# A two-layer vision tower: head maps on GpSimd, the first loads in halves, token tiles between the turnings

**Profiler page.** One profiled execution on the slowest core, in us unless ns is written; L12 is line 12 of the kernel. 1 busy time (PEld: TensorE's weight loads), 2 busy tenths in 40 slices (PEclk: granted clock), 3 DMA queues, 4 the chain that ended last, 5 costly groups with the idle time before them and its releaser, 6 DMA issues.

```text
span 544.9 us, 10542 instructions
## 1 busy us (share of the span) xinstructions
PE 465.7 (85%) x3776; PEld 442.5 (81%) x3776; DVE 342.3 (63%) x1011; ACT 274.7 (50%) x624; POOL 268.8 (49%) x335
## 2 busy tenths in 40 slices
PE   2858877979797979688898889779999999999993
PEld 2847866979696969587897779779999989899992
DVE  4776347444746574558765788489965687564541
ACT  4324545374557544674467477566347444444331
POOL 0425543243536323476585579975664247334341
PEclk9969878588889898889799899999999999999998
DMA  8800010500020005000302227001300030003000
GB/s 343 346 1 1 1 40 0 145 2 0 1 92 0 1 2 192 0 2 1 90 2 82 81 93 223 0 2 55 102 18 1 1 104 10 7 2 102 18 2 17
DMA packets 21637, 29.75 MB, mean 55 GB/s; under 512 B 7264, under 2 KB 17320, under 8 KB 21072
## 3 DMA queue, kind: packets, MB, share of 16 engines
q1 hardware_dynamic: 21584, 29.07, 16.1%
HBM read 28.07 MB, written 0.99 MB: 53 GB/s over the span
## 4 chain that ended last, share of the span: by engine, by line
PE 53%; DVE 21%; ACT 12%; issue 8%; POOL 3%; DMA 1%; DVEq 0%; POOLq 0%; ACTq 0%
PE banks L222 20%; ACT xn L287 4%; PE banks L657 4%; PE banks L633 2%; DVE z_raw L1701 2%; PE banks L1914 2%; PE banks L1910 2%; PE banks L1912 2%; PE banks L1915 2%; PE banks L1911 2%; PE banks L1814 2%; DVE score_max_recip L543 2%; PE banks L2052 1%; PE banks L2053 1%; PE banks L2054 1%
## 5 line engine op out<-in xcount | busy, mean ns | idle before, releaser
L1086 POOL TENSOR_TENSOR z<-z_raw,zh 128x296 fp32r<-128x296 f32 x136 | 111.7, 822 | 184.5 <-ACT zh L1280 184.2
L1280 ACT ACTIVATE zh<-z_raw 128x296 fp32r<-128x296 f32 x136 | 60.6, 445 | 68.1 <-DVE z_raw L1701 67.1
L1688 DVE TENSOR_TENSOR z_raw<-gates,banks 128x296 f32<-128x296 f32 (+1 forms) x88 | 40.3, 458 | 43.0 <-PE banks L222 34.6
L1275 ACT ACTIVATE banks<-banks 128x296 f32<-128x296 f32 x72 | 29.0, 403 | 50.6 <-PE banks L222 50.5
L222 PE MATMUL banks<-xh,gate_up_high 128*128 128x296 f32 x144 | 46.5, 323 | 3.1 <-DVE z_raw L1701 1.6
L222 PE MATMUL banks<-xh,big 128*128 128x296 f32 x128 | 36.5, 370 | 13.6 <-DVE z_raw L1701 13.5
L1272 ACT ACTIVATE banks<-banks,pack 128x296 f32<-128x296 f32 x64 | 30.6, 478 | 27.2 <-PE banks L222 27.1
L222 PE MATMUL banks<-xr,gate_up_low 128*128 128x296 f32 x144 | 43.1, 300 | 0.0
L222 PE MATMUL banks<-xl,gate_up_high 128*128 128x296 f32 x144 | 43.1, 300 | 0.0
L222 PE MATMUL banks<-xr,gate_up_high 128*128 128x296 f32 x144 | 43.1, 299 | 0.0
L222 PE MATMUL banks<-xh,gate_up_low 128*128 128x296 f32 x144 | 43.0, 298 | 0.0
(11 more groups left out here) (268 smaller groups left out, 1544.9 us busy)
## 6 DMA issues: line engine op xcount, KB each, us to landing
gates<-gate_rows_of_chunks SPq DMA_DIRECT2D x68, 148.0 KB, 3.7
gate_up_low_raw<-in_w_ffn SPq DMA_DIRECT2D x9, 512.0 KB, 4.7
big_raw<-in_w_ffn SPq DMA_DIRECT2D x3, 1024.0 KB, 14.6
big_raw<-in_patches SPq DMA_DIRECT2D x3, 888.0 KB, 10.8
down_low_raw<-in_w_ffn SPq DMA_DIRECT2D x9, 128.0 KB, 4.5
mid_raw<-in_w_att SPq DMA_DIRECT2D x1, 1152.0 KB, 7.5
mid_raw<-in_patches SPq DMA_DIRECT2D x1, 888.0 KB, 4.8
out<-h SPq DMA_DIRECT2D x4, 222.0 KB
```

The costliest lines, as they stand in the source:

```text
L1086: pool.tensor_tensor(zl[:, s % RING1], zg[:, s % RING1], zh[:, s % RING1].bitcast(F32), ALU.subtract).then_inc(low_done, 1)
L1275: act.activation(gate_bank(s), gate_bank(s), ACT.Silu).then_inc(activated, 1)
L1280: act.activation(zh[:, s % RING1], zg[:, s % RING1], ACT.Copy).then_inc(high_done, 1)
L1688: dve.tensor_tensor(z[q:q + n], gates[e][q:q + n], banks[q:q + n, UP, 0:NT], ALU.mult).then_inc(times_up_done, 2 * n // 128)
```

**Starting point.**

| | us |
|---|---|
| median of three runs | 550.48 |
| the three runs | 550.48, 550.69, 545.26 |
| profiled execution: its own time | 546.7 |
| profiled execution: span | 544.9 |
| TensorE matmuls busy in the span | 465.7 (85%) |
| VectorE busy | 342.3 (63%) |
| ScalarE busy | 274.7 (50%) |
| GpSimd busy | 268.8 (49%) |
| TensorE busy from 20 to 32 us | 5.09 of 12 |

**Task.**

```python
def _L0_tok_ref(contactMap, W_proj, b_proj, cls_token, pos_embedding):
    patches = extract_patches(contactMap, PATCH)
    enc = jnp.einsum('bnd,dh->bnh', patches, W_proj) + b_proj
    ...
    enc = jnp.concatenate([cls, enc], axis=1)
    return enc + pos_embedding

def _L0_attn_ref(hidden_states, basis_w, core, head_residual, value_w, value_b):
    ...
    latent = jnp.einsum('bnh,rh->bnr', hidden_states, basis_w)
    centered = head_residual - jnp.mean(head_residual, axis=0, keepdims=True)
    head_mats = core[None, :, :] / float(nh) + centered
    scores = jnp.einsum('bnr,hrs,bms->bhnm', latent, head_mats, latent)
    scores = scores / math.sqrt(float(r))
    probs = jax.nn.softmax(scores, axis=-1)
    ...

h = _L0_tok_ref(x, ...)
h = h + _L0_attn_ref(_layernorm(h, axis=-1), ...)
h = h + _L0_ffn_ref(_layernorm(h, axis=-1), ...)
h = h + _L1_attn_ref(_layernorm(h, axis=-1), ...)
h = h + _L1_ffn_ref(_layernorm(h, axis=-1), ...)
```

**Patch.** The seven VectorE steps that make the head maps become seven GpSimd steps, one ScalarE copy (`mh`) and one VectorE step (`ml`). The mean over the heads is summed by halving additions on GpSimd instead of one reduction. The first chunk's patches and the token weights are loaded, rounded and split in two halves (three of six slices each). The low part of the second chunk's patches stands ahead of the sum of the position rows. The token tiles `tok(2, 0)` and `tok(2, 1)` move on TensorE from behind the latents to behind the first and the second turning, and the additions that empty the second chunk's banks move on VectorE ahead of the steps that they stood behind.

```diff
@@ -452,9 +452,16 @@
 
 
     setup, const_in = sem("setup_vec"), sem("const_in")
+    def x_half(k):
+        return slice(KP // 2 * NT * k, KP // 2 * NT * (k + 1))
+
+    def w_half(k):
+        return slice(SZ_TOK // 2 * k, SZ_TOK // 2 * (k + 1))
+
     x_in = [sem("patches%d_in" % n) for n in range(NC)]
-    x_hi, x_lo, x_lo0 = sem("patches_high"), sem("patches_low"), sem("first_patches_low")
-    tokw_in, tokw_hi, tokw_lo = sem("tok_weights_in"), sem("tok_weights_high"), sem("tok_weights_low")
+    x_hi, x_lo = sem("patches_high"), sem("patches_low")
+    first_in, first_hi, first_lo = sem("first_half_in"), sem("first_halves_high"), sem("first_halves_low")
+    maps = sem("head_maps")
     attw_in, attw_hi, attw_lo = sem("att0_weights_in"), sem("att0_weights_high"), sem("att0_weights_low")
     f0_in = [sem("ffn0_weights%d_in" % k) for k in range(4)]
     f0_hi, f0_lo = sem("ffn0_weights_high"), sem("ffn0_weights_low")
@@ -926,8 +933,10 @@
             def patches(n):
                 sp.dma_start(x_raw[n], a["patches"][128 * n:128 * n + 128, :]).then_inc(x_in[n], 16)
 
-            patches(0)
-            sp.dma_start(wtok_raw[:, SZ_TOK:], a["w_tok"]).then_inc(tokw_in, 16)
+            for k, landed in ((0, first_in), (1, x_in[0])):
+                m, w = x_half(k), w_half(k)
+                sp.dma_start(x_raw[0][:, m], a["patches"][0:128, m]).then_inc(landed, 16)
+                sp.dma_start(wtok_raw[:, SZ_TOK:][:, w], a["w_tok"][:, w]).then_inc(landed, 16)
             patches(1)
             sp.dma_start(pack[:], a["pack"]).then_inc(const_in, 16)
             sp.dma_start(hrt, a["hrt"][:, 0:NH * RK].rearrange("q (h r) -> q h r", h=NH)).then_inc(const_in, 16)
@@ -1003,6 +1012,24 @@
 
         @block.gpsimd
         def _(pool):
+            def head_maps(pool):
+                flat = uh[:].rearrange("q a b c -> q (a b c)")
+                part = flat[:, 992:992 + 4 * RK]
+                pool.wait_ge(const_in, N_CONST)
+                pool.tensor_tensor(part, flat[:, 0:4 * RK], flat[:, 4 * RK:8 * RK], ALU.add).then_inc(maps, 1)
+                pool.wait_ge(maps, 1)
+                pool.tensor_tensor(part, part, flat[:, 8 * RK:12 * RK], ALU.add).then_inc(maps, 1)
+                pool.wait_ge(maps, 2)
+                pool.tensor_tensor(part[:, 0:2 * RK], part[:, 0:2 * RK], part[:, 2 * RK:4 * RK], ALU.add).then_inc(maps, 1)
+                pool.wait_ge(maps, 3)
+                pool.tensor_tensor(hset[:, 1, :], part[:, 0:RK], part[:, RK:2 * RK], ALU.add).then_inc(maps, 1)
+                pool.wait_ge(maps, 4)
+                pool.tensor_tensor(hset[:, 2, :], hset[:, 0, :], hset[:, 1, :], ALU.subtract).then_inc(maps, 1)
+                pool.wait_ge(maps, 5)
+                pool.tensor_scalar(hset[:, 1, :], hset[:, 2, :], 1.0 / NH, 0.0, ALU.mult, ALU.add).then_inc(maps, 1)
+                pool.wait_ge(maps, 6)
+                pool.tensor_tensor(hrt, hrt, hset[:, 1, :].unsqueeze(1).to_broadcast([128, NH, RK]), ALU.add).then_inc(maps, 1)
+
             def patches_low(n):
                 pool.wait_ge(x_hi, n + 1)
                 pool.tensor_tensor(x_low[n], x_raw[n], x_high[n % 3][:].bitcast(F32), ALU.subtract).then_inc(x_lo, 1)
@@ -1013,6 +1040,7 @@
                 pool.tensor_tensor(big0_l[:, m], big0_raw[:, SZ_FFN0:2 * SZ_FFN0][:, m], big0_h[:, m].bitcast(F32),
                                    ALU.subtract).then_inc(f0_lo, 1)
 
+            head_maps(pool)
             norm_pool(pool, n_early(0))
             patches_low(2)
             value_bias_pool(pool, 0)
@@ -1157,15 +1185,17 @@
                     act.wait_ge(tok_done.sem, tok_done.at(min(k + 1, 2), 2))
                 act.activation(big0_h[:, m], big0_raw[:, SZ_FFN0:2 * SZ_FFN0][:, m], ACT.Copy).then_inc(f0_hi, 1)
 
-            patches_high(0)
-            act.wait_ge(tokw_in, 16)
-            for k in range(2):
-                m = slice(SZ_TOK // 2 * k, SZ_TOK // 2 * (k + 1))
-                act.activation(wt_h[:, m], wtok_raw[:, SZ_TOK:][:, m], ACT.Copy).then_inc(tokw_hi, 1)
+            for k, landed in ((0, first_in), (1, x_in[0])):
+                m, w = x_half(k), w_half(k)
+                act.wait_ge(landed, 32)
+                act.activation(x_high[0][:, m], x_raw[0][:, m], ACT.Copy).then_inc((first_hi, x_hi)[k], 1)
+                act.activation(wt_h[:, w], wtok_raw[:, SZ_TOK:][:, w], ACT.Copy).then_inc(first_hi, 1)
             patches_high(1)
             act.wait_ge(attw_in, 16)
             act.activation(w0h, watt_raw[:, SZ_ATT0:], ACT.Copy).then_inc(attw_hi, 1)
             patches_high(2)
+            act.wait_ge(maps, 7)
+            act.activation(mh[:], hrt.rearrange("q h r -> q (h r)"), ACT.Copy, scale=RK ** -0.5).then_inc(maps, 1)
             norm_act(act, n_early(0), 0, xn1)
             turned_act(act, n_early(0), None, T_BANK)
             rest_act(act, n_early(0), None, T_BANK)
@@ -1387,16 +1417,19 @@
             dve.memset(gx[:], 0.0).then_inc(setup, 1)
             dve.memset(lbd, 0.0).then_inc(setup, 1)
             dve.memset(pts[:], 0.0).then_inc(probs_zero, 1)
-            dve.wait_ge(x_hi, 1)
-            dve.tensor_tensor(x_low[0], x_raw[0], x_high[0][:].bitcast(F32), ALU.subtract).then_inc(x_lo0, 1)
             for k in range(2):
-                m = slice(SZ_TOK // 2 * k, SZ_TOK // 2 * (k + 1))
-                dve.wait_ge(tokw_hi, k + 1)
-                dve.tensor_tensor(wt_l[:, m], wtok_raw[:, SZ_TOK:][:, m], wt_h[:, m].bitcast(F32), ALU.subtract).then_inc(tokw_lo, 1)
+                m, w = x_half(k), w_half(k)
+                if k:
+                    dve.wait_ge(x_hi, 1)
+                else:
+                    dve.wait_ge(first_hi, 1)
+                dve.tensor_tensor(x_low[0][:, m], x_raw[0][:, m], x_high[0][:, m].bitcast(F32), ALU.subtract).then_inc(first_lo, 1)
+                dve.wait_ge(first_hi, 2 + k)
+                dve.tensor_tensor(wt_l[:, w], wtok_raw[:, SZ_TOK:][:, w], wt_h[:, w].bitcast(F32), ALU.subtract).then_inc(first_lo, 1)
+            dve.wait_ge(x_hi, 2)
+            dve.tensor_tensor(x_low[1], x_raw[1], x_high[1][:].bitcast(F32), ALU.subtract).then_inc(first_lo, 1)
             dve.wait_ge(const_in, N_CONST)
             dve.tensor_tensor(row["pos"], row["pos"], row["bproj"], ALU.add).then_inc(setup, 1)
-            dve.wait_ge(x_hi, 2)
-            dve.tensor_tensor(x_low[1], x_raw[1], x_high[1][:].bitcast(F32), ALU.subtract).then_inc(x_lo0, 1)
 
             def tok_add(n, i):
 
@@ -1419,31 +1452,20 @@
             dve.wait_ge(h0_done.sem, h0_done.at(0, 2))
             plain(dve)
             stats_of(n_early(0), 0)
-            dve.tensor_reduce(hset[:, 1, :], hrt.rearrange("p h r -> p r h"), X, ALU.add).then_inc(setup, 1)
-            dve.wait_ge(setup, 5)
-            dve.tensor_tensor(hset[:, 2, :], hset[:, 0, :], hset[:, 1, :], ALU.subtract).then_inc(setup, 1)
-            dve.wait_ge(setup, 6)
-            dve.tensor_scalar(hset[:, 1, :], hset[:, 2, :], 1.0 / NH, None, ALU.mult).then_inc(setup, 1)
-            dve.wait_ge(setup, 7)
-            dve.tensor_tensor(hrt, hrt, hset[:, 1, :].unsqueeze(1).to_broadcast([128, NH, RK]), ALU.add).then_inc(setup, 1)
-            dve.wait_ge(setup, 8)
-            dve.tensor_scalar(hrt, hrt, RK ** -0.5, None, ALU.mult).then_inc(setup, 1)
-            dve.wait_ge(setup, 9)
-            flat = hrt.rearrange("q h r -> q (h r)")
-            dve.tensor_copy(mh[:], flat).then_inc(setup, 1)
-            dve.wait_ge(setup, 10)
-            dve.tensor_tensor(ml[:], flat, mh[:].bitcast(F32), ALU.subtract).then_inc(setup, 1)
+            tok_add(1, 0)
+            dve.wait_ge(maps, 8)
+            dve.scalar_tensor_tensor(ml[:], hrt.rearrange("q h r -> q (h r)"), RK ** -0.5, mh[:].bitcast(F32),
+                                     ALU.mult, ALU.subtract).then_inc(maps, 1)
             dve.wait_ge(attw_hi, 1)
             dve.tensor_tensor(w0l, watt_raw[:, SZ_ATT0:], w0h.bitcast(F32), ALU.subtract).then_inc(attw_lo, 1)
             turned_dve(dve, n_early(0), None, T_BANK)
+            tok_add(1, 1)
             rest_dve(dve, n_early(0), None, T_BANK)
             for b in range(2):
                 dve.tensor_copy(vmask[:, 6 * b:6 * b + 6].rearrange("q (j s) -> q j s", s=2),
                                 const[0:VR, C_VM:C_VM + GH].unsqueeze(2).to_broadcast([VR, GH, 2])).then_inc(sum_cols, 1)
             repeat(dve, 0, 1)
             repeat(dve, 0, 2)
-            for i in range(2):
-                tok_add(1, i)
             latents_dve(dve, 0)
             dve.wait_ge(sum_cols, 2)
             for p in range(NP):
@@ -2039,16 +2061,19 @@
             def tok(n, p):
 
                 out = banks[0:RT, p // 2, D * (p % 2):D * (p % 2) + D]
-                if p == 0:
+                if p == 0 and n:
                     pe.wait_ge(x_hi, n + 1)
-                    pe.wait_ge(x_lo if n >= 2 else x_lo0, n - 1 if n >= 2 else n + 1)
+                    if n == 1:
+                        pe.wait_ge(first_lo, 5)
```

(10 more changed lines are left out.)

**Outcome.** Run time went down by 0.54%.

| | before | after |
|---|---|---|
| median of 20 runs, us | 547.41 | 545.26 |
| lowest to highest, us | 545.26 to 550.9 | 541.93 to 547.71 |
| profiled execution, us | 546.7 | 543.18 |
| its span, us | 544.9 | 541.4 |
| TensorE busy from 20 to 32 us | 5.09 of 12 | 9.10 of 12 |

The ratio is 0.9946, with a 95% interval of 0.9923 to 0.9968: the change makes the kernel about 3 us faster (547.41 x 0.0054 = 2.96), where 540 us and some 9 us had been predicted. The two profiled executions differ by 3.5 us, about the measured gain.

The account below looks back on a forecast made before the run. The prediction took TensorE to wait for preparation, VectorE's head maps and 36 token matmuls before the score chain. An earlier chain, less 1 us for statistics, left about 9: 550.48 - 9, somewhat less, gives 540 us, range 534 to 546.

Parts of the forecast that it names:

- the two token tiles go into TensorE's idle time: Third chunk's token matmuls, filling 36 to 40 us, move ahead into idle TensorE time, taking 4.00 us off the path.
- near 30 to 31 us: Start of the score chain, behind third chunk's low part, tiles, rest-turning and latents; claimed instead of 40.02 us.
- The halves at the start: First patches and token weights: halving both preparations saves roughly (1.69 + 2.01)/2, less some overlap: 2 us.
- The low part of the third chunk: Needed by the moved token tiles; a 4.00 us operation put at about 20.5 to 24.5 us.
- near the first statistics: Head maps on GpSimd, begun at 13.03 us and taking about 5 with handoffs, end there and delay the norm little.
- A VectorE operation is again held by GpSimd: Strongest way to slower: maps hold VectorE, norm starts 4 us late, ending at 556 us; slower by over 1%: 0.04.
- VectorE's statistics return about 1 us: In the score chain: statistics stand ahead of VectorE's share and cost about 1 us, leaving about 9 us gain.
- What follows is an ordered chain, and I expect it to keep the gain: After the score chain, TensorE's ordered work keeps the gain of about 9 us to the end.

Follow-up runs that it names:

- the late added matmuls alone: The whole change plus only the last 23 of 72 unread matmuls, before the second value tile and first two turnings of the probabilities; 543.06 us, ratio 0.989.
- The two partial sets of added matmuls: The whole change plus only the first 49 unread matmuls (up to and inside the score chain), 543.51 us; or only the last 23, 543.06 us.

**Why the prediction was wrong.**

**The direction was right; the size of the gain was not.** The forecast was 540 us (534 to 546), by a sum that took about 9 us from 550.48; the gain is 2.96 us, to a median of 545.26. That 545.26 still lies below 546 is luck: the 550.48 was the median of three runs, and over 20 runs the kernel before has 547.41; the same gain taken from 550.48 would have ended at 547.5.

**Main cause.** Taking the head maps off VectorE is worth more than the whole change shows: with the maps on GpSimd alone (and the additions of the second chunk earlier) the kernel took 540.33 us, ratio 0.9861 (0.9787 to 0.9934). By the start of the expert work that run is 9.2 us ahead of the kernel before (95.58 us against 104.79), about what the forecast expected (over the whole kernel its ratio makes 7.6 us), and the whole change is 1.5 us ahead (103.28). Moving the two token tiles ahead of the latents, one in front of the second turning and one behind it, which the prediction counted as a saving, leaves TensorE waiting and then idle in pieces, its granted clock falls to half, and a large part of the gain is lost again. Adding 72 useless matmuls to the whole change in those idle places kept the clock at 1.00 from 24 to 60 us and brought the time to 538.71 us, ratio 0.9851 against 0.9946. With only the tiles put back behind the latents the kernel took 542.04 us, ratio 0.9893, so the move costs about 2.9 us of the 5.9 that this kernel gains. The intervals of this run and of the whole change (0.9854 to 0.9932 and 0.9923 to 0.9968) still touch, so for the move alone the stronger evidence is the trace: the first maximum of the scores at 39.77 us with the tiles put back, at 41.57 with them moved, and the start of the expert work at 99.79 and 103.28.

**The step "the two token tiles go into TensorE's idle time" failed.** It took the 4.00 us that these 36 matmuls filled from 36 to 40 us before as a cost on the path. They were also what brought the clock back: in that stretch it rose from 0.54 (36 to 38 us) to 1.00 (38 to 40 us), and the values and scores behind it took 1.92 us to VectorE's first maximum. With the tiles gone from there, TensorE was busy 3.88 of the 6 us from 32 to 38, in pieces with no gap over 1.10 us, the clock fell to 0.50 in 38 to 40 us, and the same matmuls took 3.16 us. The two stretches, the kernel before and after:

```profile
38.00:40.00 2.00, 2.00 (x25) 2.00 (x24) 0.58 (x5) 0.00 (x0) 1.21 (x2) 1.00 0.02 4
38.00:40.00 2.00, 2.00 (x11) 2.00 (x12) 0.93 (x2) 2.00 (x2) 0.46 (x2) 0.50 0.00 0
```

With the tiles put back, and with the added matmuls, they took 1.92 and 1.91 us. The Trainium skill says in "TensorE: Matmul & The Clock Gate", section "A second HAM failure mode: psum-queue depth-cycling", that in one kernel frequent small idles between groups of matmuls made the clock swing between its two levels. The trace agrees: 3.88 busy us of 6, gaps of 1.10 us at most, and then 0.50. The page is about a loop over PSUM banks; here it is a chain that waits for VectorE and ScalarE. Idle time in pieces does not always do it: with the tiles put back TensorE was busy 2.93 of the 4 us from 40 to 44, and the clock read 1.00 up to 52 us.

**The start of the score chain, "near 30 to 31 us", came at 34.43.** Three terms were off.
- The halves at the start were to save 2 us. The last addition of the first chunk ended its wait at 17.81 us instead of 18.43, so 0.62. TensorE did begin 2.43 us earlier, at 7.66 us instead of 10.09, but the second half was not there: ScalarE waited 1.40 us for the weights and began it at 7.80 us, while the undivided weights had been in by 7.14, and TensorE stood waiting between the halves for 1.20 us. DMA moved 281 GB/s in the first 10 us and 315 before. In the run with the tiles put back, also with halves, that addition stood at 18.87, and with whole loads and the maps alone at 18.23, so no gain of the halves is shown. With the tiles put back the token matmuls came every 0.16 us until 16.1 us, where with the whole change that ended at 13.7; why is open.
- The low part of the third chunk was put at 20.5 to 24.5 us; it ran from 23.47 to 27.43. The maps did end near the first statistics, as forecast: 19.18 us, with the statistics from 18.51 to 19.96. But the norm's multiplication on GpSimd took 1.81 us instead of 0.28, while VectorE ran two operations with both inputs in SBUF from 21.50 to 23.17. So the first turning came at 25.56 us, later than the 24.64 of before.
- The moved tile had to wait for that low part, 1.53 us after the first turning, and then ran at half clock: 27.54 to 30.46, 2.92 us, where 18 matmuls at 0.09 us take 1.6.

**"A VectorE operation is again held by GpSimd" came the other way round.** The risk was seen with the roles exchanged, and priced: the norm 4 us late, in a case that ended at 556 us, outside the range. The pair exists in both traces: before, VectorE's addition of the maps took 4.85 us beside GpSimd's 4.00 us one; after, GpSimd's 0.28 us step took 1.81. The Trainium skill says in "SBUF — State Buffer", section "Who interferes with whom", that a VectorE instruction with two SBUF inputs contends with a GpSimd instruction that reads SBUF, that the pair of ports they share is an exclusive lock, and that the order of issue decides which one is blocked. Both cases agree in kind. The starts in the traces do not give that order away: in both, the one that took longer shows the earlier start, VectorE 22.52 against 22.55 and GpSimd 21.43 against 21.50.

**"VectorE's statistics return about 1 us" was right.** These are the second chunk's, which come ahead of VectorE's copies in the score chain. From the start of the score chain to the first value matmul it was 2.75 us before and 3.98 after, 1.2 more, of which about 0.3 is clock: with the added matmuls at full clock it was 3.70.

**"What follows is an ordered chain, and I expect it to keep the gain" failed once more.** From the first to the second set of softmax exponentials the stretch grew from 37.95 to 38.97 us, as the clock was at 0.57 from 54 to 62 us (0.79 before) after TensorE had been busy 0.84 us of 52 to 54. With the late added matmuls alone it took 35.80 us at a clock of 1.00. Which of these falls a kernel meets seems to be set by what happens earlier: with the maps alone the same stretch took 34.00 us at 1.00, with the tiles put back 37.86 at 0.81, without an edit there.

**What stays open.** Each of these traces is one execution, and the 20 runs of one kernel spread over 5.6 us before and 5.8 us after. The profiled pair gains another 1.6 us between 118 and 130 us, far behind the change, where the clock was 0.86 before and 1.00 after. That is about half of the 3.5 us between the two profiles, and no experiment was made on it. The two partial sets of added matmuls do not add up to the whole: they bring the expert work forward by 2.2 and 2.3 us, all 72 by 7.1; a start that was 0.6 to 0.7 us later in both partial runs is a part of it, the rest is open. Nor was the norm freed of the hold on GpSimd by itself.

**What to carry to other kernels.**

Matmuls in front of a chain of short, waiting matmuls are not only a cost: before moving them into an earlier gap, look at the granted clock on both sides and ask what will keep TensorE busy when they are gone. Take apart a change of several parts and time its simplest part alone; here the first part alone took 540.33 us (ratio 0.9861) and all of them 545.26 (0.9946). Before moving an operation to GpSimd, list which VectorE operations with two SBUF inputs will then run beside the small steps that follow it there.

**What was not expected of the hardware.**

- The clock fell with no long gap: 3.88 busy us in 6, gaps up to 1.10 us, then 0.50. 72 matmuls without use made the kernel about 5 us faster than it was without them (ratio 0.9851 against 0.9946).
- A step of 74x4 elements on GpSimd stretched from 0.28 to 1.81 us beside two VectorE operations of 0.94 and 0.81 us, one behind the other, and ended at 23.24 us, just behind the second one's 23.17. In all six traces with the maps on GpSimd it took 1.79 to 1.81 us.
- Halving the first transfers lowered the rate at the start, 315 to 281 GB/s over the first 10 us (279 to 292 in the five traces with halves, 315 and 317 in the two without), and the second half came later than the undivided weights had.
- The granted clock reads 1.00 from 0 to 20 us in every profile here, although the token matmuls follow each other every 0.16 us until 13.8 us in the kernel before and every 0.09 us afterwards. At the start the spacing of the matmuls tells the clock, not that column.
